# Graph network, edge rounds: POOL's program written out per unit, indices read in place, norms scaled inside the squares

### Which function is being tuned?

```python
def _l2norm(x):
    n = jnp.sqrt(jnp.sum(x * x, axis=-1, keepdims=True))
    return x / jnp.maximum(n, EPS)

def _gcn_conv(x, W, b, src, dst, dinv):
    h = x @ W
    norm = dinv[src] * dinv[dst]
    agg = jax.ops.segment_sum(h[src] * norm[:, None], dst, num_segments=x.shape[0])
    agg = agg + (dinv * dinv)[:, None] * h
    return agg + b

x = _l2norm(_gcn_conv(node_embedding, W1, b1, src, dst, dinv))
def f(z):
    z1 = _l2norm(_gcn_conv(z, Wf1, bf1, src, dst, dinv))
    return _gcn_conv(z1, Wf2, bf2, src, dst, dinv) + z
k1 = f(x); k2 = f(x + 0.5 * k1); k3 = f(x + 0.5 * k2); k4 = f(x + k3)
x = x + (k1 + 2.0 * k2 + 2.0 * k3 + k4) / 6.0
return _gcn_conv(x, W2, b2, src, dst, dinv)
# the whole: layernorm(x + that)
```

### What was edited?

POOL's part of the edge rounds is no longer a loop: every unit is written out, so that its index columns are constants, and the indirect DMAs read `src_row`, `src_row2` and `out_idx` in place; the index copies, their tiles and their semaphores go. The scatter no longer waits for the one before the last (DVE still does, ahead of writing `YO`). In the norms, ACT squares with a scale (root of the degree times the shrink factor, a column per norm), and its root lands beside a precomputed clamp; DVE takes the larger of the pair with a `tensor_reduce` and inverts it straight into `eSD`. That larger value is also the kept coefficient of rounds 1, 3 and 5, so the product that made it goes. In norm rounds of POOL, other work is as it was; PE and SP are untouched. Columns that hold the factors are set up ahead of round 0 and of rounds 2, 4 and 6. Four small tiles move into the dense stage's share of memory.

The core of the diff:

```diff
@@ gather (POOL)
-                        if s == 0 or not isinstance(u, int) or u >= RING:
-                            wait_apart(pool, summed, q * 2 - 2 * (RING - 1))
-                        else:
-                            wait_apart(pool, summed, s * UNITS * 2)
-                        nc.gpsimd.tensor_copy(idx[r][:, :], rows_[:, bass.ds(u * G, G)]).then_inc(idx_staged, 1)
-                        wait_apart(pool, idx_staged, q + 1)
+                        wait_apart(pool, summed, max(q * 2 - 2 * (RING - 1), s * UNITS * 2))
                         for g in range(G):
                             pool.indirect_dma_start(out=GA[r][:, g, 0:width(s)], out_offset=None, in_=table_,
-                                                    in_offset=bass.IndirectOffsetOnAxis(ap=idx[r][:, g:g + 1], axis=0)
+                                                    in_offset=bass.IndirectOffsetOnAxis(ap=rows_[:, u * G + g:u * G + g + 1], axis=0)
                                                     ).then_inc(src_in[r], 16)
@@ scatter (POOL)
-                        wait_apart(pool, scat[p], (u - p) * 16)
-                        nc.gpsimd.tensor_copy(oidx[p][:, :], out_idx[:, bass.ds(u * G, G)]).then_inc(scat_idx, 1)
-                        wait_apart(pool, scat_idx, u + 1)
                         wait_apart(pool, y2_done, u + 1)
                         for g in range(G):
-                            pool.indirect_dma_start(out=out, out_offset=bass.IndirectOffsetOnAxis(ap=oidx[p][:, g:g + 1], axis=0),
+                            pool.indirect_dma_start(out=out, out_offset=bass.IndirectOffsetOnAxis(ap=out_idx[:, u * G + g:u * G + g + 1], axis=0),
@@ POOL's round
-                    positions(pool, at)
+                    for u in range(-LEAD, UNITS + 2):
+                        at(u, u % RING, lambda off, u=u: 0 <= u + off < UNITS)
@@ squares (ACT)
                             ins = nc.scalar.activation(SQ[:, g, :], UB[p][:, g, :], ACT.Square,
+                                                       scale=shrunk[NORM_L.index(s)][:, bass.ds(u * G + g, 1)],
                                                        accum_out=en2[p][:, g:g + 1])
-                        nc.scalar.activation(ert[p][:, :], en2[p][:, :], ACT.Sqrt).then_inc(e_root, 1)
+                        nc.scalar.activation(pairs[NORM_L.index(s)][:, bass.ds(u * G, G), 0:1], en2[p][:, :].unsqueeze(2),
+                                             ACT.Sqrt).then_inc(e_root, 1)
@@ ahead of round 0 (DVE)
+                def least(n, root_of):
+                    nc.vector.tensor_scalar(pairs[n][:, :, 1:2], root_of[:, :].unsqueeze(2), EPS_OF[n] * SHRINK_OF[n], None,
+                                            ALU.mult).then_inc(prepared, 1)
+                for n in range(5):
+                    root_of = droot if n else kept[4]
+                    nc.vector.tensor_scalar(shrunk[n][:, :], root_of[:, :], SHRINK_OF[n], None, ALU.mult).then_inc(prepared, 1)
+                    if n < 2:
+                        least(n, root_of)
@@ scale (DVE)
-                        dve.wait_ge(e_root, n)
-                        nc.vector.tensor_scalar(ecl[p][:, :], ert[p][:, :], EPS_OF[NORM_L.index(s)], SHRINK_OF[NORM_L.index(s)],
-                                                ALU.max, ALU.mult).then_inc(e_recip, 1)
-                        dve.wait_ge(e_recip, n * 2 - 1)
-                        nc.vector.reciprocal(eS[p][:, :], ecl[p][:, :]).then_inc(e_recip, 1)
-                        if s in (1, 3, 5):
-                            nc.vector.tensor_tensor({1: c1w, 3: c2w, 5: c3w}[s][:, cols], ecl[p][:, :], droot[:, cols],
-                                                    ALU.mult).then_inc(norm_kept, 1)
-                        dve.wait_ge(e_recip, n * 2)
+                        dve.wait_ge(e_root, u + (m * UNITS + 1))
+                        nc.vector.tensor_reduce(kept[m][:, cols], pairs[m][:, cols, :], AX.X, ALU.max).then_inc(e_recip, 1)
+                        dve.wait_ge(e_recip, u + (m * UNITS + 1))
+                        wait(dve, ztil, u + (s * UNITS - 1))
+                        dve.sem_inc(waited, 1)
+                        ins = nc.vector.reciprocal(eSD[p][:, :], kept[m][:, cols])
                         if s == 0:
-                            nc.vector.tensor_tensor(ZT[:, cols, D:D + 1], eS[p][:, :].unsqueeze(2), dinv[:, cols].unsqueeze(2),
-                                                    ALU.mult)
-                        nc.vector.tensor_tensor(eSD[p][:, :], eS[p][:, :], (dinv if s else dinv2)[:, cols],
-                                                ALU.mult).then_inc(e_scale, 1)
+                            ins.then_inc(e_early0, 1)
+                            dve.wait_ge(e_early0, u + 1)
+                            ins = nc.vector.tensor_tensor(ZT[:, cols, D:D + 1], eSD[p][:, :].unsqueeze(2),
+                                                          droot[:, cols].unsqueeze(2), ALU.mult)
+                        ins.then_inc(e_scale, 1)
```

More of the change, by code:

```diff
@@ L109, in bass_gnn_rk4_resnorm @@
         k_bc = sb("k_bc", [P, D], fp32)
-        b2_bc = sb("b2_bc", [P, 1, D], fp32)
         dinv = sb("dinv", [P, ET], fp32)
@@ L118, in bass_gnn_rk4_resnorm @@
         src_row2 = sb("src_row2", [P, ET], i32)
-        self_idx = sb("self_idx", [P, ET], i32)
         out_idx = sb("out_idx", [P, ET], i32)
-        src_idx = sb("src_idx", [P, ET], i32)
-        slot_row = sb("slot_row", [P, ET], i32)
         def three_products(out_, high_, low_, weight, blocks, start, stop=True, resumed=False):
@@ L150, in bass_gnn_rk4_resnorm @@
         dense = ExitStack()
+        self_idx = sb("self_idx", [P, ET], i32, dense)
+        src_idx = sb("src_idx", [P, ET], i32, dense)
+        slot_row = sb("slot_row", [P, ET], i32, dense)
+        b2_bc = sb("b2_bc", [P, 1, D], fp32, dense)
         bias_y = sb("bias_y", [P, G, H], fp32r, dense)
@@ L974, in bass_gnn_rk4_resnorm @@
             droot = sb("droot", [P, ET], fp32, c)
-            c1w = sb("c1w", [P, ET], fp32, c)
+            kept = [sb(f"kept{n}", [P, ET], fp32, c) for n in range(5)]
+            shrunk = [sb(f"shrunk{n}", [P, ET], fp32, c) for n in range(5)]
+            pairs = [sb(f"pairs{n}", [P, ET, 2], fp32, c) for n in range(2)]
+            pairs = [pairs[n % 2] for n in range(5)]
             c13 = sb("c13", [P, ET], fp32, c)
             c14 = sb("c14", [P, ET], fp32, c)
-            c2w = sb("c2w", [P, ET], fp32, c)
-            c3w = sb("c3w", [P, ET], fp32, c)
             CR = [sb(f"CR{g}", [P, H], fp32, c) for g in range(G)]
-            idx = [sb(f"idx{r}", [P, G], i32, c) for r in range(RING)]
-            oidx = [sb(f"oidx{p}", [P, G], i32, c) for p in range(2)]
             GA = [sb(f"GA{r}", [P, G, H], fp32, c) for r in range(RING)]
@@ L1015, in bass_gnn_rk4_resnorm @@
             zt_in = [sem(f"zt_in{p}", c) for p in range(2)]
-            idx_staged = sem("idx_staged", c)
             src_in = [sem(f"src_in{r}", c) for r in range(RING)]
@@ L1034, in bass_gnn_rk4_resnorm @@
             e_scale = sem("e_scale", c)
+            e_early0 = sem("e_early0", c)
             e_own = sem("e_own", c)
-            norm_kept = sem("norm_kept", c)
+            coefficients = sem("coefficients", c)
             rt_done = sem("rt_done", c)
@@ L1049, in bass_gnn_rk4_resnorm @@
             b3_in = [sem(f"b3_in{p}", c) for p in range(2)]
-            scat_idx = sem("scat_idx", c)
             scat = [sem(f"scat{p}", c) for p in range(2)]
@@ L1157, in _ @@
                 pool.memset(CR[1][:, :], 0.0).then_inc(carried, 1)
-                pool.wait_ge(prepared, 5)
+                pool.wait_ge(prepared, 14)
                 for s in range(ROUNDS):
@@ L1197, in drift @@
                     def drift(u, p):
-                        wait_apart(pool, norm_kept, UNITS + 4)
+                        wait_apart(pool, coefficients, 4)
                         wait_apart(pool, e_early, u + (PROD_L.index(s) * UNITS - 1))
@@ L1317, in _ @@
                 act.wait_ge(carried, 1)
+                act.wait_ge(prepared, 13)
                 for s in range(ROUNDS):
@@ L1401, in _ @@
                 dve.wait_ge(prepared, 4)
+                def least(n, root_of):
+                    nc.vector.tensor_scalar(pairs[n][:, :, 1:2], root_of[:, :].unsqueeze(2), EPS_OF[n] * SHRINK_OF[n], None,
+                                            ALU.mult).then_inc(prepared, 1)
+                nc.vector.tensor_scalar(kept[4][:, :], droot[:, :], 1.0, None, ALU.mult).then_inc(prepared, 1)
+                dve.wait_ge(prepared, 5)
+                nc.vector.tensor_tensor(kept[4][:, :], kept[4][:, :], droot[:, :], ALU.mult).then_inc(prepared, 1)
+                dve.wait_ge(prepared, 6)
+                for n in range(5):
[3 more added lines that the diff above has]
+                        least(n, root_of)
+                dve.wait_ge(prepared, 13)
                 dve.wait_ge(seg_in, 16)
@@ L1408, in _ @@
```

(32 more changed lines are left out.)

### Where does the old version spend its time?

One profiled execution on the slowest core, in us unless ns is written; L12 is line 12 of the kernel. 1 busy time (PEld: TensorE's weight loads), 2 busy tenths in 40 slices (PEclk: granted clock), 3 DMA queues, 4 the chain that ended last, 5 costly groups with the idle time before them and its releaser, 6 DMA issues. The chain is left out here.

```text
span 5820.1 us, 115551 instructions
## 1 busy us (share of the span) xinstructions
PE 4311.5 (74%) x26353; PEld 3692.0 (63%) x26353; DVE 3818.4 (66%) x11223; ACT 2914.7 (50%) x10502; POOL 3519.1 (60%) x4036
## 2 busy tenths in 40 slices
PE   5787778888888888888867666567666666555666
PEld 4777777777778888877856555345445534454466
DVE  5666666666777777777747555359639936995355
ACT  3555555555666666666637433455445543333422
POOL 3777776666655545454436555567667656675566
PEclk8989889999999999999979656899999998888987
DMA  2444443333333333333334222444445544554422
GB/s 78 124 119 118 124 122 113 107 110 109 112 113 116 115 113 117 111 118 116 113 114 94 67 78 76 128 138 130 128 146 162 163 144 141 156 160 138 125 74 67
DMA packets 577660, 683.13 MB, mean 117 GB/s; under 512 B 66856, under 2 KB 439867, under 8 KB 577430
## 3 DMA queue, kind: packets, MB, share of 16 engines
q1 hardware_dynamic: 516438, 537.87, 27.3%
q0 software_dynamic: 61120, 144.14, 10.5%
HBM read 254.30 MB, written 428.31 MB: 117 GB/s over the span
## 5 line engine op out<-in xcount | busy, mean ns | idle before, releaser
L1249 PE MATMUL AB<-GA,SM 128*128 128x256 f32 (+1 forms) x2000 | 664.6, 418 | 442.5 <-DMA GA<-table_w,idx 175.0
L1254 PE MATMUL AB<-CR,M 128*128 128x256 f32 (+1 forms) x2000 | 687.8, 429 | 400.5 <-ACT CR L1332 393.6
L672 ACT ACTIVATE square<-U 128x256 f32<-128x256 f32 x1600 | 652.5, 410 | 412.6 <-DVE U L738 387.5
L842 POOL TENSOR_TENSOR WO<-U,S 128x512 f32<-128x512 f32 x400 | 415.5, 1042 | 731.6 <-DVE S L769 659.8
L721 DVE TENSOR_TENSOR LO<-TB,HI 128x512 fp32r<-128x512 f32 x800 | 551.6, 689 | 411.8 <-ACT HI L657 409.0
L1176 POOL DMA_INDIRECT GA<-table_w,idx x600 | 607.4, 1012 | 345.6 <-POOL idx L1173 242.1
L657 ACT CAST HI<-TB 128x512 fp32r<-128x512 f32 x800 | 465.1, 581 | 656.5 <-PE TB L136 644.4
L1249 PEld LDWEIGHTS AB<-GA,SM 128*128 128x128 f32 x2000 | 386.4, 219 | 581.7 <-ACT CR L1332 186.9
L1254 PEld LDWEIGHTS AB<-CR,M 128*128 128x128 f32 x2000 | 367.2, 214 | 604.8 <-ACT CR L1332 580.3
L1439 DVE TENSOR_TENSOR WB<-AB,ZT 128x512 f32<-128x512 f32 (+1 forms) x500 | 317.5, 635 | 571.1 <-ACT CR L1332 568.9
L129 PE MATMUL MB<-nw_hi,LO 128*128 128x256 f32 x2400 | 689.9, 287 | 0.0
(11 more groups left out here) (296 smaller groups left out, 13643.0 us busy)
## 6 DMA issues: line engine op xcount, KB each, us to landing
table_w<-WO SPq DMA_DIRECT2D x400, 256.0 KB, 2.0
table_w<-ZT SPq DMA_DIRECT2D x300, 256.0 KB
B<-table_w SPq DMA_DIRECT2D x300, 256.0 KB, 4.3
table_w<-WE SPq DMA_DIRECT2D x200, 256.0 KB, 2.0
table_ws<-WS SPq DMA_DIRECT2D x200, 256.0 KB, 2.0
table_x<-xt SPq DMA_DIRECT2D x200, 132.0 KB, 1.8
table_sx<-XS SPq DMA_DIRECT2D x200, 132.0 KB, 1.7
xt<-in_x_dram SPq DMA_DIRECT2D x200, 128.0 KB, 2.2
```

The source lines that it names most:

```text
L672: sq = nc.scalar.activation(square[l][:, g, :], of, ACT.Square, scale=SHRINK_OF[s], accum_out=norm2[l][:, g:g + 1])
L842: nc.gpsimd.tensor_tensor(to[:, :, :], of[:, :, :], S[l][:, :].unsqueeze(2).to_broadcast([P, G, H]), ALU.mult).then_inc(w_done[l], 1)
L1249: nc.tensor.matmul(AB[v % 2][:, g, 0:w], SM[v % 2][:, g, :], GA[v][:, g, 0:w], start=True, stop=False)
L1254: nc.tensor.matmul(AB[p][:, g, 0:w], M0[p][:, g, :], CR[1 - g][:, 0:w], start=False, stop=True).then_inc(summed, 1)
```

### How fast was the old version?

| | |
|---|---|
| time, median of 3 (lowest to highest) | 5835.49 us (5828.65 to 5837.6) |
| profiled execution: its own time, its span | 5821.74 us, 5820.1 us |
| busy: PE, weight loads, DVE, ACT, POOL | 4311.5, 3692.0, 3818.4, 2914.7, 3519.1 us |
| of that DMA_INDIRECT gathers, L1176 | 607.4 us, x600, mean 1012 ns |
| idle before them, mostly after the index copy L1173 | 345.6 us |
| PE `AB<-CR,M`, L1254 | 687.8 us, 400.5 us idle before |
| mean granted PE clock | 0.897 of full speed |

### What did the forecast say?

POOL was taken to pace the hop rounds, round 0 and the last, DVE rounds 3, 5 and 7; 110 + 20 + 75 + 60 + 10 = 275 us, taken as 250, gave 5,585 us, range 5,520 to 5,670.

### What happened to the run time?

New time over old: 0.9527, so faster.

The changed kernel takes 5556.23 us (median of 4, 5546.27 to 5565.35) against 5832.07 us before, measured beside it: a ratio of 0.9527, 95% interval 0.9507 to 0.9547. That is 276 us less.

A forecast was written before the change was run, and what follows sets the result against it.

The forecast's parts named there:

- Hop rounds: Four edge rounds paced by POOL: without index copy and wait, 50 units each save 0.55 us, 110 us in all.
- the carried row: In hop rounds, the row going from PE to ACT and back twice a unit should stop the pace near 2.7 us.
- a round's fill and drain: In the edge rounds, these stay, so 250 us was taken instead of the summed 275 us.
- Last round: Final edge round: two index copies a unit, for gather and scatter, go; 1.5 us counted, 75 us for 50 units.
- Round 0: First edge round: gathered at a pace like the hop rounds', so a gain of 20 us.
- gathered at a like pace: Round 0's pace taken as like that of the POOL-paced hop rounds; basis for its 20 us gain.
- Rounds 3, 5 and 7: DVE sets the pace; its held 1.25 us product goes and ACT can scale earlier: 35, 20 and 5 us gained.
- the hold would go on to the comparison: Rounds 3, 5 and 7: DVE's next instruction, L1421, can be held likewise (1.49 us for two), so most hold stays.
- Round 1: This edge round loses one small instruction from its chain: 10 us gained.
- The rival of a slow written-out program: Fetching POOL's program stalls 1.05 us in each of 300 units, costing 315 us, ending near 5,900 us; slower 0.04.

### Why was the prediction right?

**Main cause.** The gain is POOL's index copy with the wait behind it, in the rounds that POOL paces. In the hop rounds (2, 4, 6 and 8, which only scale and store) a unit fell from 3.2 to 2.6 us, in the last round from 6.9 to 5.2; the four hops gave 142 us and the last round 80, of 276. It is shown from both sides: with POOL's part alone the kernel took 5542.33 us, with the norms alone 5826.98 (5827.35 before), and with POOL's program written out but the copies put back, 5818.03. POOL's timeline gives the size: the copy 0.2 us, then 0.81 us until the first gather starts, where 0.30 us lie between consecutive gathers, so 0.2 + 0.81 - 0.30 = 0.7 us a unit. Copy and wait were only removed together, and only with the loop written out; whether a loop could read the indices in place as cheaply was not tried.

**Hop rounds, forecast 110 us: right, too small.** The forecast stopped the pace at 2.7 us, at the carried row that passes between PE and ACT. It was 2.6 us: two gathers with their gaps are 2.52, POOL stood 0.30 to 0.31 us between nearly all of them, as it does when it waits for nothing, and so still paces these rounds. The carried row didn't bind. Nor were the 25 us borne out that the forecast took off for a round's fill and drain: a hop round gave 35 to 36 us, 0.7 for each of its 50 units.

**Last round, forecast 75 us, measured 80: right**, for the reason given, two copies with their waits. By POOL's timeline before, the scatter's copy took 0.21 us with 1.01 behind it, the gather's 0.21 with 0.86; less 0.30 each, that is 1.69 us a unit, where the pace fell by 1.63. The scatter's earlier wait, which went as well, stood ahead of its copy, and there POOL lost nothing (0.0 us idle, 5510 to 5780 us before):

```profile
L1213 POOL COPY oidx<-out_idx 128x2 int32 x39 | 8.2, 209 | 0.0
```

**Round 0, forecast a gain of 20 us, measured a loss of 19: wrong.** The step that failed is "gathered at a like pace", taken to mean paced by the gathers. Its 3.43 us a unit resembled the hops' pace, but a loop of DVE and ACT set it: DVE's `UB` (the rows that are squared), ACT's squares and root, DVE's norm, comparison and next `UB`. POOL got its 0.7 us and then waited for PE; with POOL's part alone round 0 changed by 1 us. The new norm made that loop longer: each square with a scale column took 501 ns instead of 409, and with the column left out 0.29 of the 0.54 us a unit came back. Of that, 0.18 is the length of two squares, and 0.11 is that the first of them starts later behind `UB`. The rest is later starts along the loop, as medians of 36 units: the root began 0.10 us later after the squares, the reduce 0.37 us after the root began where the clamp before began 0.24 us after it, and the inverse 0.33 us after the reduce where it was 0.20; one product's step of 0.11 us went. In all 36 units the root, the reduce and the first square have a register instruction of their engine right ahead of them that was not there before (their tiles are now addressed by the loop's unit), and the inverse has an added wait, for ACT's scaling of an earlier unit. The first square lost this instruction, and its 0.11 us, when the column was left out; that the other three are late for the same kind of reason is read, not tried.

The Trainium skill says in "ScalarE: Activation LUTs", section "What ACT_TABLE_LOAD costs", that each pointer operand of 128 x 1 adds about 93 ns to an ACTIVATE. The trace agrees: 501 - 409 = 92 ns.

**Rounds 3, 5 and 7, forecast 60 us, measured 53: right in sum by luck, wrong in split and in whom it was credited to.** Forecast were 35, 20 and 5 us, measured 31, 8 and 14. In these rounds DVE's tiny instructions are held while POOL's `tensor_tensor` runs beside them, and the forecast gave the gain to one of them, the norm's product, which the change drops. The norms alone gave 28 us there (8, 11 and 9), and 23 of them went back into round 0. POOL's part alone gave 42, of which 27 in round 3: with the copies gone POOL started its own arithmetic earlier, so that DVE's clamp was held no more, 979 to 196 ns. The forecast that the hold would go on to the comparison (`SM`, which builds the matrix) was right: with the norms alone it rose from 304 to 776 ns on the mean. Only both parts together took nearly all of the hold away: in stretches of round 3 DVE was busy 230 of 240 us before and 160 of 220 us after, where it waited for ACT's root (20.8 us) and for loads (17.8 us), so the pace fell less than the busy time:

```profile
L1483 DVE SCALAR_TENSOR_TENSOR B<-B,c 128x256 f32<-128x256 f32 x82 | 36.1, 481 | 18.3 <-DMA B<-table_w 17.8
...
L1433 DVE TENSOR_SCALAR SM<-seg_bc,seg_col 128x128 f32 (+1 forms) x80 | 25.0, 352 | 7.2 <-issue 7.2
...
L1542 DVE TENSOR_REDUCE kept<-pairs (+1 forms) x42 | 6.6, 157 | 20.8 <-ACT pairs L1353 20.8
```

(Groups of DVE in round 3 of the changed kernel, 3880 to 4100 us: busy us, mean ns, then idle before and what ended it.)

The Trainium skill names the lock in "SBUF — State Buffer", section "SBUF: two separate sides": DVE instructions in a two-port mode, or with two inputs in SBUF where POOL's reads SBUF too, and POOL's instructions take one pair of ports in turn, each for its whole length. The rows of round 3 agree: before, the 128 x 2 product, two inputs in SBUF, took 1027 ns on the mean and ended 0.02 us (median) after POOL's `tensor_tensor` beside it, while with the norms alone the reduce took 157 ns beside it. The clamp, with one input, was held as well (979 ns); whether it runs in such a mode no run here shows.

**Round 1, forecast 10 us, measured 15: right in size**, but mostly not by the instruction that the norm lost: POOL's part alone gave 12 there, the norms alone 1. How POOL's part gave it was not looked into.

**The rival of a slow written-out program** didn't come: written out, POOL's gathers have 0.30 us between them, as the second gather of a unit had in the loop (0.31), and with the copies put back the written-out kernel took 5818.03 us where the looping one, with the same norms, took 5826.98.

**The sum.** 276 us measured, 275 added up, 250 taken: that the terms add up so closely is luck, as the hops' excess of 32 us nearly made up for round 0's miss of 39. Round by round the traces give 271 us. The norms as a whole gave nothing on their own (ratio 0.9994, 0.9984 to 1.0004); beside POOL's part they changed no time that these runs can tell (5556 against 5542 us, ratios with overlapping intervals). With the scale column left out, and with it a factor of the norm, the changed kernel took 5509 us: the column took back about what the shorter norm gave (47 us against 33). The stage ahead of the edge rounds, which the change leaves alone but for the place of four small tiles and some columns set up at its end, ended 15 us later in the profiled execution after; over the kernels run here its end lay between 3047 and 3066 us, and why was not tried.

### What carries over to other kernels?

Count a small copy on the engine that issues the transfers with the wait behind it, not by its own time: 0.2 us of copy cost 0.7 us a unit, and reading the indices in place, with POOL's program written out for it, was the whole gain. Before crediting a round to an engine because its paces agree, look whether another engine keeps it waiting there: POOL's gathers of round 0 looked like those of the hops, and sparing POOL work there changed 1 us. And when an instruction that another engine's work holds up is removed, look at the one behind it: here the hold went from the product to the comparison, and was nearly gone only when POOL's work began earlier too.

### What did the runs show of the hardware?

- The first indirect transfer after POOL's own copy began 0.81 us after the copy's end in the hop rounds, whether the copy's address was a constant or came from a loop's register; in the last round it was 0.86 us for gathers and 1.01 for scatters. Transfers that waited for nothing began 0.30 us after the end of the one before.
- Beside POOL's `tensor_tensor`, DVE's 128 x 2 `tensor_scalar` took 979 ns on the mean and its 128 x 2 product 1027; the inverse (166 ns) and the reduce (157 ns) of the same columns, with the norms alone, kept their length beside it.
- A scale column added 92 ns to a square of 128 x 256 on ACT, and the first square of a unit in round 0 began 0.11 us later.
